# Complex attention block: cosines of early pairs moved beside the interaction products, a rebuilt last stage for the late pairs

## The edit

- Attend splits its outputs itself (one operation on ScalarE, one on VectorE for each of 17 steps) and stores hi and lo; interact loads both, by GpSimd's queue, and no longer splits them.
- Interact also works out |z|^2, stores it as a third state row, reads back earlier states of the same tokens and computes the cosines of the pairs for which `paired_early` holds: (0,1), (0,2), (1,2), (0,3) for all tiles and (1,3) for tiles 0 to 3. For one pair and tile that is six operations of VectorE (one on 1024, five on 512 elements a partition) and three of ScalarE (Ln, Exp, Square). The cosines go to DRAM.
- The last stage reads them back and computes (2,3), and (1,3) for tiles 4 to 7, itself. Of the 12 gain operations of a tile, 4 are on ScalarE and 8 on VectorE. The weighted states are added in twos on VectorE, so that TensorE adds two, not four. Layer norm is done tile by tile.

```diff
+            def outputs_hi(it, moved):
+                act.wait_ge(freed["dve"], moved)
+                act.wait_ge(s_out, (it + 1) * 16)
+                nc.scalar.activation(oT_[:, 0], oT[:], ACT.Identity).then_inc(s_ohi, 1)
...
+            def outputs_lo(it):
+                dve.wait_ge(s_ohi, it + 1)
+                nc.vector.tensor_tensor(oT_[:, 1], oT[:], f32(oT_[:, 0]), ALU.subtract).then_inc(s_split, 1)
...
+PAIRS = [(i, j) for j in range(N) for i in range(j)]
...
+def paired_early(i, j, tile):
+
+    return j < N - 1 or i == 0 or (i == 1 and tile < TILES - 4)
...
+            def load_out(s):
+                n, q = step_of(s)
+                at_least(pool, s_af, n_a * s)
+                for x in range(2):
+                    for ri in range(RI):
+                        for hh in range(HC):
+                            src = o_view[q, :, ri * HD:(ri + 1) * HD, x, hh, n, :].rearrange("c p t -> p c t")
+                            pool.dma_start(o_[x][hh * HD:(hh + 1) * HD, ri], src).then_inc(s_oin, 16)
...
+            def products(s, k, with_mag2):
+                b_n = len(others(s, k))
+                if b_n:
+                    dot_products(s, k, 0)
+                if with_mag2:
+                    mag2(s, k)
+                for b in range(b_n):
+                    mag2_products(s, k, b)
+                for b in range(1, b_n):
+                    dot_products(s, k, b)
+                for b in range(b_n):
+                    dve.wait_ge(s_dot, first_job(s, k) + b + 1)
+                    nc.vector.scalar_tensor_tensor(out=dots[b][:, 0], in0=dots[b][:, 0], scalar=TINY, in1=dots[b][:, 1],
+                                                   op0=ALU.add, op1=ALU.add).then_inc(s_x, 1)
...
+            for s in range(STEPS + 2):
+                n, q = step_of(s)
+                turning = s < STEPS and q == 1
+                if 2 <= s:
+                    state(s - 2, 1)
+                if 1 <= s <= STEPS:
+                    attn_lo(s - 1, 0)
+                if 2 <= s:
+                    mag2(s - 2, 1)
+                if turning:
+                    turns_lo(n, range(3))
+                if 2 <= s:
+                    cosines(s - 2, 0)
+                if turning:
+                    int_sums(n)
+                    turns_lo(n, range(3, 6))
+                if 1 <= s <= STEPS:
+                    attn_lo(s - 1, 1)
+                    attn_lo(s - 1, 2)
+                if turning:
+                    turns_lo(n, range(6, 9))
+                if 2 <= s:
+                    products(s - 2, 1, False)
+                if turning:
+                    turns_lo(n, range(9, n_t))
+                if s < STEPS:
+                    attn_sum(s)
+                if s < STEPS and q == 0:
+                    int_differences(n)
+                if 2 <= s:
+                    cosines(s - 2, 1)
+                if 1 <= s <= STEPS:
+                    state(s - 1, 0)
+                    products(s - 1, 0, True)
...
+            def weight(t):
+                dve.wait_ge(s_g, len(NEXT) * (t + 1))
                 for ri in range(RI):
...
+                    at_least(dve, s_sf, RI * (t - 1) + ri + 1)
+                    nc.vector.tensor_tensor(gz[:, :, ri], z[t % 2][:, :, ri], gain[:], ALU.mult).then_inc(s_gn, 1)
+                for ri in range(RI):
+                    dve.wait_ge(s_gn, RI * t + ri + 1)
+                    nc.vector.tensor_tensor(gz[:, 0:N // 2, ri], gz[:, 0:N // 2, ri], gz[:, N // 2:, ri], ALU.add).then_inc(s_gz, 1)
...
+            for t in range(TILES):
+                supT_lo(t, 0)
+                supT_lo(t, 1)
+                if t:
+                    ampT_lo(t - 1)
+                if t + 2 < TILES:
+                    products(t + 2)
+                if t + 1 < TILES:
+                    weight(t + 1)
+                if t:
+                    layer(t - 1)
+                if t + 2 < TILES:
+                    cosines(t + 2)
+                    gains(t + 2)
+                if t > 1:
+                    layernorm(t - 2)
+                norm(t)
+                amp_sum(t)
```

More of the change, by code:

```diff
@@ L930, in stage_interact @@
         TT = TQ // P
-        rows = sb("int_rows", [P, 3, KD, D])
-        woT = pair("woT", [P, RI, KD, D])
+        rows, a_f = shared.rows, shared.a_f
+        woT = [shared.w_T[:, s] for s in range(2)]
+        o_ = pair("out", [P, RI, KD, TQ])
         wT = pair("intT", [P, 3, KD, D])
-        o_in = sb("out_in", [P, RI, KD, TQ])
-        o_ = pair("out", [P, RI, KD, TQ])
-        a_f = sb("attn_f", [P, 2, 3, KD, TQ])
         a_ = pair("attn", [P, 3, KD, TQ])
-        k1 = sb("k1", [P, TT, D])
-        z = sb("z_out", [P, TT, RI, D])
+        z = sb("z_out", [P, TT, STATES, D])
+        prod = sb("mag2_products", [P, 2, D])
+        inv = sb("root_inverses", [P, 2, D])
+        cos = sb("cosines", [P, 2, D])
+        dots_0 = sb("dots_0", [P, RI, D])
+        other = carry.buf[:, 0:2 * STATES * D].rearrange("p (s r d) -> p s r d", s=2, r=STATES)
+        dots = [dots_0, carry.buf[:, 2 * STATES * D:2 * STATES * D + RI * D].rearrange("p (r d) -> p r d", r=RI)]
+        tiny2 = sb("tiny_squared", [P, 1])
         s_int, s_oin = sem("int_in"), sem("out_in_ready")
-        s_sums = sem("int_sums_ready")
+        s_dif, s_sum = sem("int_differences"), sem("int_sums")
         s_tf, s_thi, s_tlo = sem("turn_filled"), sem("turn_hi"), sem("turn_lo")
@@ L980, in state @@
[L980 to L1000, removed]
+            def load_rows(n):
+                sp.dma_start(rows[:, 0], int_r[n].rearrange("(m p) d -> p m d", p=P)).then_inc(s_int, 16)
+                sp.dma_start(rows[:, 1], int_i[n].rearrange("(m p) d -> p m d", p=P)).then_inc(s_int, 16)
@@ new lines, in load_other, with load_others, store_z @@
+            def load_other(j):
+                s, k, b, i = JOBS[j]
+                at_least(sp, s_dot, j - 1)
+                at_least(sp, s_p, j - 1)
+                sp.wait_ge(s_st[k], 16 * (i * NQ + step_of(s)[1] + 1))
+                sp.dma_start(other[:, j % 2], z_dram[i, rows_of(s, k)]).then_inc(s_other[j % 2], 16)
+            def load_others(s, k):
+                for j in range(first_job(s, k), first_job(s, k) + len(others(s, k))):
+                    load_other(j)
+            def store_z(s, k):
+                sp.wait_ge(s_m, TT * s + k + 1)
+                sp.dma_start(z_dram[step_of(s)[0], rows_of(s, k)], z[:, k]).then_inc(s_st[k], 16)
@@ L1002, in _ @@
+            for k in range(TT):
+                sp.wait_ge(s_st[k], 16 * STEPS)
+            for b in range(2):
+                sp.wait_ge(s_cst[b], 16 * sum(job[2] == b for job in JOBS))
         @block.gpsimd
         def _(pool):
[L1004 to L1016, removed]
@@ L1022, in _ @@
+            for s in range(STEPS):
+                load_out(s)
         @block.tensor
         def _(pe):
[L1024 to L1034, removed]
@@ L1036, in attn, with turn, turn_int @@
-            def attn(n, q):
-                s = n * NQ + q
-                pe.wait_ge(s_olo, s + 1)
+            def turn(j0, j, m, src):
+                ps = banks[ZB + j % 6]
+                at_least(pe, s_tlo, j0 + j - 5)
+                for k in range(KD):
+                    mm = nc.tensor.transpose(ps[:, k * P:(k + 1) * P], src[:, m, k * P:(k + 1) * P], const.ident[:])
+                mm.then_inc(s_tf, 1)
+            def turn_int(n, j):
+                w, m = TJ[j]
+                if j == 0:
+                    pe.wait_ge(s_int, 32 * (n + 1))
+                    at_least(pe, s_m, TT * NQ * n - 1)
+                if j == 3:
+                    at_least(pe, s_m, TT * NQ * n)
+                if m == 0 and w == 1:
+                    pe.wait_ge(s_dif, n + 1)
+                if m == 0 and w == 2:
+                    pe.wait_ge(s_sum, n + 1)
+                turn(turn_0(n), j, m, rows[:, (0, 1, 0)[w]])
@@ L1047, in attn, with product @@
                     mm.then_inc(s_af, 1)
[L1049 to L1054, removed]
+            def product(s):
+                n, q = step_of(s)
+                pe.wait_ge(s_alo, 3 * (s + 1))
+                pe.wait_ge(s_tlo, turn_0(n + 1))
                 for t in range(TT):
-                    for i in range(3):
+                    at_least(pe, s_m, TT * (s - 1) + t + 1)
+                    for i in Z_ORDER:
                         ps = banks[ZB + 3 * t + i]
@@ L1079, in _ @@
[L1079 to L1083, removed]
+            for j, (ri, m) in enumerate(WJ):
+                turn(0, j, m, carry.wo_rows[:, ri])
+            pe.wait_ge(s_tlo, len(WJ))
+            for s in range(STEPS):
+                attn(s)
+                if s:
+                    product(s - 1)
+            product(STEPS - 1)
         @block.scalar
         def _(act):
-            def turns(jobs, j0, dst, some=None):
-                for j, (w, m) in enumerate(jobs):
-                    if some is not None and j not in some:
-                        continue
```

(217 more changed lines are left out.)

754 lines of the change are left out of this document (349 added, 405 removed).

## What the kernel has to compute

```python
# B = 1024 tokens, N = 4 states of D = 512 complex numbers each, 8 heads of 64
sr, si = enc(er_...), enc(ei_...)                 # encoder, real and imaginary
mag = jnp.sqrt(ar ** 2 + ai ** 2 + 1e-08) * HD ** (-0.5)
w = jax.nn.softmax(mag, axis=-1)                  # attention among the 4 states of a token
attn_r = out_r @ Wo_r.T + bo_r
attn_i = out_i @ Wo_i.T + bo_i
R = jnp.einsum('bnd,ned->bne', attn_r, int_Wr) - jnp.einsum('bnd,ned->bne', attn_i, int_Wi)
I = jnp.einsum('bnd,ned->bne', attn_r, int_Wi) + jnp.einsum('bnd,ned->bne', attn_i, int_Wr)
phase = jnp.arctan2(Ii * Rj - Ri * Ij, Ri * Rj + Ii * Ij)
f = jnp.cos(phase) * strength[..., None]          # one cosine for each of 6 pairs of states
sup_r = jnp.einsum('bijd,bjd->bd', f, R)
sup_i = jnp.einsum('bijd,bjd->bd', f, I)
norm = jnp.sqrt(jnp.sum(sup_r ** 2 + sup_i ** 2, axis=-1, keepdims=True) + 1e-08)
mr = sup_r @ meas_Mr.T - sup_i @ meas_Mi.T        # sup_r, sup_i divided by norm before
mi = sup_r @ meas_Mi.T + sup_i @ meas_Mr.T
amp = jnp.sqrt(mr ** 2 + mi ** 2)
out = jax.nn.gelu(_ln(amp @ post_W.T + post_b, post_g, post_be), approximate=False)
```

## Where the time went without the edit

| what | value |
|---|---|
| profiled execution, its own time | 1652.45 us |
| its span | 1650.8 us |
| busy: TensorE, VectorE, ScalarE, GpSimd | 1412.6, 1026.9, 800.6, 244.4 us |
| stretch 800 to 1360 us: TensorE, VectorE, ScalarE | 483.6, 257.3, 222.6 us, clock 0.93 |
| stretch 1400 to 1600 us: TensorE, VectorE, ScalarE | 148.3, 195.8, 108.7 us, clock 0.82 |
| DMA over the span | 77 GB/s |

### Its profile

One profiled execution on the slowest core, in us unless ns is written; L12 is line 12 of the kernel. 1 busy time (PEld: TensorE's weight loads), 2 busy tenths in 40 slices (PEclk: granted clock), 3 DMA queues, 4 the chain that ended last, 5 costly groups with the idle time before them and its releaser, 6 DMA issues. The chain is left out here.

```text
span 1650.8 us, 27522 instructions
## 1 busy us (share of the span) xinstructions
PE 1412.6 (86%) x10097; PEld 1304.6 (79%) x10097; DVE 1026.9 (62%) x1671; ACT 800.6 (48%) x1295; POOL 244.4 (15%) x91
## 2 busy tenths in 40 slices
PE   6899979989989989965999999999994357777775
PEld 5799969989989989965988988888883246666664
DVE  5600167888788788773433433434424999999974
ACT  4323366675666666544433433424322855565522
POOL 2400032332233223232200200200000000000002
PEclk9999999999999999987999999999997577778887
DMA  6233210111111130004322423414124311110011
GB/s 217 86 117 123 105 64 36 64 64 51 64 64 51 64 114 38 38 26 128 107 73 72 131 54 87 117 51 102 52 83 142 113 50 53 62 63 28 6 58 51
DMA packets 56944, 126.57 MB, mean 77 GB/s; under 512 B 4864, under 2 KB 27712, under 8 KB 54720
## 3 DMA queue, kind: packets, MB, share of 16 engines
q1 hardware_dynamic: 54720, 117.55, 21.9%
q0 software_dynamic: 2176, 8.39, 1.4%
HBM read 75.07 MB, written 50.86 MB: 76 GB/s over the span
## 5 line engine op out<-in xcount | busy, mean ns | idle before, releaser
L67 PE MATMUL bank<-hT_hi,fold_hi 128*128 x768 | 220.9, 288 | 8.5 <-DVE fold_lo L861 5.7
L68 PE MATMUL bank<-hT_lo,fold_hi 128*128 x768 | 218.0, 284 | 0.0
L69 PE MATMUL bank<-hT_hi,fold_lo 128*128 x768 | 218.0, 284 | 0.0
L67 PE MATMUL bank<-out_hi,woT_hi 128*128 128x256 f32 x512 | 150.2, 293 | 11.7 <-DVE out_lo L1155 7.5
L67 PEld LDWEIGHTS bank<-hT_hi,fold_hi 128*128 128x128 f32 x768 | 148.1, 193 | 12.3 <-issue 6.4
L67 PE MATMUL bank<-intT_hi,attn_hi 128*128 128x512 f32 x384 | 151.1, 393 | 7.2 <-DVE attn_lo L1163 6.3
L68 PE MATMUL bank<-intT_lo,attn_hi 128*128 128x512 f32 x384 | 150.5, 392 | 0.0
L69 PE MATMUL bank<-intT_hi,attn_lo 128*128 128x512 f32 x384 | 150.2, 391 | 0.0
L68 PEld LDWEIGHTS bank<-hT_lo,fold_hi 128*128 128x128 f32 x768 | 148.2, 193 | 0.0
L69 PEld LDWEIGHTS bank<-hT_hi,fold_lo 128*128 128x128 f32 x768 | 148.1, 193 | 0.0
L68 PE MATMUL bank<-out_lo,woT_hi 128*128 128x256 f32 x512 | 146.0, 285 | 0.0
(11 more groups left out here) (227 smaller groups left out, 3759.6 us busy)
## 6 DMA issues: line engine op xcount, KB each, us to landing
attended<-oT SPq DMA_DIRECT2D x17, 1024.0 KB, 3.9
out_in<-attended SPq DMA_DIRECT2D x64, 256.0 KB, 6.9
states<-z_out SPq DMA_DIRECT2D x16, 1024.0 KB, 4.7
folded_weights<-fold_out SPq DMA_DIRECT2D x32, 384.0 KB, 2.3
carry<-folded_weights SPq DMA_DIRECT2D x32, 384.0 KB, 4.9
z_in<-states SPq DMA_DIRECT2D x5, 2048.0 KB, 8.0
carry<-states SPq DMA_DIRECT2D x3, 2048.0 KB, 8.7
int_rows<-in_L_rec_int_Wr POOLq DMA_DIRECT2D x4, 1024.0 KB, 5.8
```

Source lines behind the costliest of these rows:

```text
L67: nc.tensor.matmul(out, lh, rh, start=first, stop=False)
L68: nc.tensor.matmul(out, lh, rl, start=False, stop=False)
L69: return nc.tensor.matmul(out, ll, rh, start=False, stop=last)
```

## Timing with the edit

Change in run time: -3.1%.

The kernel after takes 1601.3 us, median of 4 runs (1597.0 to 1604.8), beside 1653.2 us for the kernel before on the same chips. The ratio is 0.9685, 95% interval 0.967 to 0.970. The time lies in the stated range and 17 us above the predicted 1584.

The account below looks back on a forecast made before the run. TensorE was taken to pace interact and VectorE the last stage. From 1653 us, 110 less in the last stage, 40 more in interact and 4 more in attend gave 1587; the stated forecast was 1584 us, range 1545 to 1614.

Parts of the forecast that it names:

- The last stage: Last stage, paced by VectorE: 28 us a tile, first weighting 20 us earlier, tail of 45: about 275 us, 110 less.
- TensorE's loop: Last stage: TensorE's add, split, last layer and measure for a tile, put at 22 to 28 us.
- One late pair: Last stage: each pair computed there costs VectorE 4.8 us a tile, from operations of about 0.7 and 1.2 us.
- Interact: Interact, paced by TensorE at 28.5 us a step: grows by 40 us, 30 from added VectorE work and waits, 10 from last cosines.
- its waits for Ln and Exp: Interact: VectorE waits behind table loads of 1.28 us; about 5 us lost in each affected step, 30 us in all.
- the cosines after the last product: End of interact: the last cosines, worked out after the last product, add 10 us.
- the other side: Loads, stores and crossed waits stretch interact steps to 36 us, last-stage tiles to 38 us: 1665 us; slower 0.04.
- Attend: Attend: an added split on engines with room and a longer last store cost 4 us.
- Adding in twos on VectorE: Last stage: weighting and adding in twos together put at 6.8 us of VectorE's time a tile.

## Looking back

### Why the prediction was right in its direction, and where it was off

**The main cause, stated outright.** The kernel got 52 us shorter (48 in the profiled executions) because the last stage, which VectorE paces, lost 142 us of VectorE's work (346.3 to 204.6 us busy) and with it 125 us of its time (384.5 to 259.5), most of all through the cosines of four or five of six pairs, which moved into a stage where VectorE had been busy 190 us of 514. Of the 125 us, 68 were given back in interact and 9 ahead of it. That pairs make the difference is shown for ten of the 36 moved cosines (one for a pair and a tile) by moving them back and leaving all else of the rebuilding: VectorE got 40 us more work in the last stage, the stage got 37.7 us longer, a tile with three late pairs took 33.2 us beside 29.0 with two, and the kernel took 1620.4 us beside 1601.3. At 37.7 us for ten, 36 would be some 136 us, an estimate that covers all of the 125. What the rest of the rebuilding (gains on ScalarE, layer norm tile by tile, TensorE's order) does by itself was not run, so its share is not shown.

**The last stage: right in its mechanism, its terms off both ways.** Forecast were 24 us of VectorE a tile with one late pair and 29 with two, 28 on average with TensorE's loop, and 110 us less in all. Measured were 23.2 and 29.0 us for those tiles, and 125 us less in all. The forecast for the whole stage was about 275 us, from three terms: the first weighting some 20 us earlier, seven times 28 us, and a tail of 45. With the first weighting of the kernel before at 45.6 us after the start of its stage, these come to 267 us and not 275, so 8 of the 15 us of difference are in the sum itself. The measured terms are 23.3 us to the first weighting (1366.7), 182.1 us for seven tiles (the last is weighted from 1548.8) and 54.1 us of tail, 259.5 together. So a tile took 26 us, not 28, since the last two have no pair to prepare for a later one and run at TensorE's pace, 22.7 and 20.9 us: 14 us less. The tail was forecast 9 us too short; before it was 59.6.

**One late pair: mis-sized.** Its cost was summed from the durations of its operations, 4.8 us; measured from the pitch of the tiles it is 4.15 (33.18 less 29.03). Operations of VectorE on 512 elements last 0.69 us in the rows but follow each other each 0.6 us: two in a row are one merged row of 1.28 or 1.29. Here the sum of durations is too long by 16%.

**Interact: the step that failed.** The forecast was 40 us more: 30 for VectorE's work and its waits for Ln and Exp, 10 for the cosines after the last product. It was 68.3. The second part was about right: after its last product TensorE waits 18.2 us for the end of the stage, before 5.3, so 12.9 more. The first part had the wrong wait and the wrong overlap. VectorE did wait for ScalarE's steps of the roots, 52.1 us in interact (waits of VectorE, 755 to 1345 us: total, times, longest):

```profile
DVE cosines L1343 <- ACT cosines L1229: 52.1, 13, 10.0
```

But VectorE had room for it: all of TensorE's waits on other engines (rows marked issue among them, those for outputs and for the end left out) are 21.1 us, and were 18.8 before. That is 2.3 us more where 30 were forecast; with outputs and states relieved, which uncovers what they hid, it is 8.5 more. What stretched the stage is a wait that the forecast had in its case for the other side alone: TensorE waits 50.2 us for the attended outputs, before 7.5, so 42.7 more. The last 10 us of the 68.3 are TensorE being busy longer for the same 2912 matmuls (492.6 beside 482.7 us), at a granted clock of 0.92 in place of 0.98. The 50.2 us are:

- 12.6 us in the first step, where TensorE has nothing else to do until all of 2 MB has landed. With 1 MB it was 8.3; before, with 1 MB and a split behind it, 7.5.
- 13.0 us in the second. Both parts are loaded straight into the tiles that TensorE reads, so this load starts at 792.7 us, when the products of the first step are through with them. From the third step on there is another product to make meanwhile, in the second there is none. Before, the outputs went into a buffer of their own that was free after its split, and the second step had no such wait. With the high parts alone, as many bytes as before, 8.2 of the 13.0 us stay, and the transfers landed after 6.1 us in the median, before 6.9. That points to the later start for these 8.2 us; the other 4.8 go with the size.
- 24.6 us in five later steps, when earlier states, doubled outputs, z, cosines and new weights move together. The transfers of low parts landed after 8.5 us in the median and after 22.1 us at the most; the outputs of the kernel before took 6.9 and at most 8.5.

With the high parts alone the kernel took 1571.1 us, 30 less, and interact 549.0 us. With the reads of earlier states cut to 6 KB each it took 1585.0 us, 16 less, with 30 us of waits left, 25 of them in the first two steps. With both it took 1569.6 us: the doubled load is the larger cause, and the reads lengthen the same wait. Loading both parts into second buffers was not tried; it would show what the later start costs in the later steps.

The Trainium skill bears on the later steps: "DMA: Bandwidth & Descriptors", section "SWDGE vs HWDGE vs iDMA", has transfers issued from GpSimd and from SyncE served by the same 16 DMA engines. The runs agree: the outputs ride GpSimd's queue and the states SyncE's, and with the states' reads cut the waits for outputs fell from 50.2 to 30 us and the longest landing of a low part from 22.1 to 13.3 us.

**Attend: right in kind, 5 us too small.** The stage before interact ends 8.8 us later, forecast were 4. The last sum of VectorE ends 2.1 us later (749.8 us, before 747.7). After it the kernel now makes the high parts (1.91 us) and the low parts (2.29 us), and then stores 2 MB, which lands after 6.3 us, before 1 MB after 3.8. The forecast counted the longer store; the split it took as hidden on engines with room, and for the last of the 17 steps nothing is left to hide it.

**Adding in twos on VectorE: no effect.** It was costed at 2.4 us of VectorE a tile, with TensorE relieved. Undone alone, the kernel took 1600.1 us beside 1601.3, with ratios to before of 0.9684 and 0.9685. Three of the four tiles with two late pairs took 26.8 us in place of 29.0, and that was lost again in others: 2.1 us in the remaining one, 1.6 in the tile with one late pair, 2.5 in the last two tiles, which TensorE paces: 6.2 of 6.8 us. This part of the change moved the load between two engines that are nearly level.

**The other side, and luck.** The case for 1665 us had each interact step stretched from 28.5 to 36 us by the loads and stores of states and outputs, and 38 us a tile in the last stage. The first was the real mechanism, at a smaller size: relieving the outputs and the reads took 36.6 us off interact, 2.3 a step. The second did not come; no tile took more than 29.0 us there. That the total came within 17 us is in part luck: interact was 28 us worse than forecast, with a cause that the sum did not hold, attend 5 us worse, and the last stage 15 us better.

### What to carry to other kernels

Work moved from the stage that an engine paces to one where it stands idle is paid for in that stage's other resources: take its bytes and its buffers into the sum beside the engine's busy time. Here VectorE had room for 155 us more, and the transfers didn't. When a load goes straight into the tiles that the matmuls read, ask what is left to do between the last read of one step and the first of the next. And where two engines are nearly level, as VectorE and TensorE in the last stage here, expect little from shifting work from one to the other.

### What the runs showed of the hardware

TensorE's granted clock was higher where it was kept busier, and that hid part of its added work. In the same stretch of the last stage (1400 to 1560 us), first the kernel after, then the one with four states added on TensorE:

```profile
1400.00:1560.00 160.00, 137.78 (x647) 116.60 (x646) 143.50 (x193) 84.19 (x133) 0.00 (x0) 0.83 0.33 118
```

```profile
1400.00:1560.00 160.00, 152.60 (x875) 131.69 (x874) 126.53 (x175) 85.08 (x135) 0.00 (x0) 0.95 0.29 106
```

With 35% more matmuls TensorE was busy 11% longer, at a granted clock of 0.95 in place of 0.83. In the first it stood still 4 to 6 us ahead of the turning of the amplitudes in each tile with two late pairs, in the second at most 1.6 us. The busy share of the same stretch doesn't give the clock: in the kernel after TensorE was busy 94% of 1543.8 to 1566.5 us at 0.78, right behind a wait of 4.0 us (the row at 1545.18), and 94% of 1566.5 to 1587.3 us at 1.00. A doubling of matmuls of one kind should not be costed at the mean of the clock that the trace of before shows.

Two causes of one wait don't add: 33.6 and 20.8 us of interact alone, 36.6 us together.
